# A four-layer graph network on one core: the attention's weighting of the values as one block per graph, full-width turning of the maxima, and the blocks placed anew

**Profile.** One profiled execution on the slowest core, in us unless ns is written; L12 is line 12 of the kernel. 1 busy time (PEld: TensorE's weight loads), 2 busy tenths in 40 slices (PEclk: granted clock), 3 DMA queues, 4 the chain that ended last, 5 costly groups with the idle time before them and its releaser, 6 DMA issues.

```text
span 912.4 us, 23531 instructions
## 1 busy us (share of the span) xinstructions
PE 837.2 (92%) x6360; PEld 654.0 (72%) x6360; DVE 737.0 (81%) x3093; ACT 735.0 (81%) x1793; POOL 491.4 (54%) x1129
## 2 busy tenths in 40 slices
PE   3478999999999999999999999999999999998753
PEld 2346677787777877877877778787778777776542
DVE  4646788999988989989999988899999998866541
ACT  1135788999998998988998989999889989888652
POOL 3224566556656556565566565565655665444311
PEclk9569999999999999999999999999999999999885
DMA  4432222222222232322122222332232211100000
GB/s 121 100 92 72 70 70 77 75 56 76 63 68 66 59 77 77 78 77 77 54 68 75 65 66 61 76 77 77 77 77 54 77 58 38 37 8 7 6 7 11
DMA packets 91538, 57.63 MB, mean 63 GB/s; under 512 B 10897, under 2 KB 87185, under 8 KB 91409
## 3 DMA queue, kind: packets, MB, share of 16 engines
q1 hardware_dynamic: 90016, 55.29, 22.8%
q10 hardware_dynamic: 1392, 0.85, 0.3%
HBM read 39.07 MB, written 16.78 MB: 61 GB/s over the span
## 4 chain that ended last, share of the span: by engine, by line
PE 74%; DVE 9%; issue 7%; DMA 3%; SPq 2%; ACT 2%; POOL 2%; DVEq 0%; POOLq 0%; ACTq 0%
PE small L1149 11%; PE small L1407 10%; PE small L1381 8%; PE small L1343 6%; PE small L1331 6%; PE st_ps L1282 5%; PE s_ps L1254 5%; PE o_ps L1298 5%; PE st_ps L1284 5%; PE small L1231 3%; DVE u_rel L1042 2%; DVE e_gat L1018 2%; DVE masked L938 2%; PE small L1357 2%; PE small L1320 2%
## 5 line engine op out<-in xcount | busy, mean ns | idle before, releaser
L938 DVE CUSTOM_DVE_ANT_0 masked<-s_ps,pen 128x256 bf16<-128x256 f32 x512 | 192.0, 417 | 12.7 <-PE s_ps L1254 12.7
L653 ACT ACTIVATE pT<-st_ps 128x512 f32<-128x512 f32 x256 | 145.1, 596 | 17.4 <-PE st_ps L1284 17.2
L1381 PE MATMUL small<-hT_rel,hTa 128*128 128x256 f32 x512 | 135.0, 387 | 1.7 <-ACT vals_gat L706 1.0
L1042 DVE COPY_PREDICATED u_rel<-rel_is,small 128x512 f32<-128x512 uint16 x128 | 93.6, 731 | 26.1 <-PE small L1381 24.1
L1254 PE MATMUL s_ps<-ks,qs 96*128 96x256 bf16 x512 | 95.4, 280 | 8.0 <-DMA ks<-scratch_dram 6.4
L1284 PE MATMUL st_ps<-qs,ks 98*128 98x256 bf16 x512 | 99.4, 275 | 0.0
L1282 PE MATMUL st_ps<-pen,identb 128*128 128x512 bf16 x256 | 99.2, 387 | 0.0
L1381 PEld LDWEIGHTS small<-hT_rel,hTa 128*128 128x128 f32 x512 | 88.7, 193 | 11.9 <-DVE u_rel L1042 1.8
L1018 DVE CUSTOM_DVE_ANT_0 e_gat<-u_gat,pen 128x256 f32<-128x256 f32 x128 | 70.1, 584 | 11.1 <-ACT u_gat L719 11.1
L1298 PE MATMUL o_ps<-pT,v_aug 128*32 128x256 f32 x1024 | 76.2, 392 | 1.0 <-ACT pT L653 1.0
L1284 PEld LDWEIGHTS st_ps<-qs,ks 98*128 98x128 bf16 x512 | 50.9, 99 | 34.7 <-issue 1.9
(11 more groups left out here) (157 smaller groups left out, 2216.9 us busy)
## 6 DMA issues: line engine op xcount, KB each, us to landing
scratch_dram<-parts SPq DMA_DIRECT2D x32, 384.0 KB, 2.4
qs<-scratch_dram SPq DMA_DIRECT2D x192, 64.0 KB, 2.9
ks<-scratch_dram SPq DMA_DIRECT2D x192, 64.0 KB, 3.0
adj_i<-in_adj_dram SPq DMA_DIRECT2D x32, 256.0 KB, 2.8
x<-in_x_dram SPq DMA_DIRECT2D x32, 128.0 KB, 2.7
out_dram<-x SPq DMA_DIRECT2D x32, 128.0 KB, 2.6
w_in<-in_L_gnn_W_dram ACTq DMA_DIRECT2D x2, 256.0 KB, 5.7
qs<-mT SPq DMA_DIRECT2D x32, 8.0 KB
```

The costliest lines, as they stand in the source:

```text
L653: act.activation(pT[:, s % 4], st_ps[:, s % 2], ACT.Exp, scale=QK_SCALE).then_inc(exp_done, 1)
L938: ins = dve.tensor_tensor_reduce(masked[:, t, i], s_ps[:, t, i], pen0[:, g.place(R_PEN0), t], -1.0, -LOWEST, ALU.add, ALU.min, mx[:, g.pla ...
L1042: dve.copy_predicated(u_t["rel"][:, g.place(R_U)], rel_is[:, r], bank(use)[:, :].rearrange("p (t n) -> p t n", t=T)).then_inc(rel_picked, 1)
L1381: ins = pe.matmul(bank(use)[:, t * N:(t + 1) * N], hTa[:, r, t * P:(t + 1) * P], hT_t["rel"][:, g.place(2)], start=True, stop=True)
```

**Starting point.**

| quantity | value |
|---|---|
| median of 3 runs | 917.6 us (915.77 to 917.79) |
| profiled execution | 914.22 us, span 912.4 us, granted clock 0.954 |
| busy in the span | TensorE 837.2 us (92%), VectorE 737.0 (81%), ScalarE 735.0 (81%), GpSimd 491.4 (54%) |
| TensorE busy by stretch | 0 to 100 us: 64.05; 300 to 500: 198.86; 850 to 912.4: 31.65 |
| one iteration in the steady part | 25.06 us (maxima turned at 453.41 and at 503.55 us, two iterations apart) |
| `weigh_values` on TensorE | 1,024 instructions, 32 per graph: blocks of 16, 8 and 8 |
| pair of 128x128 f32 transposes | 0.22 us from its start to the next block's (512.70 to 512.92 us) |

**Reference program.**

```python
h = jnp.maximum(_layernorm(x), 0.0)
# layer 0: attention over the symmetric adjacency, 8 heads of 16, then a feed-forward part
q, k, v = heads(h @ Wqkv.T + bqkv)
scores = jnp.einsum('bhqd,bhkd->bhqk', q * scale, k)
scores = jnp.where(allowed[:, None], scores, -jnp.inf)
attn = jax.nn.softmax(scores, axis=-1)
ctx = jnp.einsum('bhqk,bhkd->bhqd', attn, v)
y = _layernorm(h + ctx @ Wo.T + bo, ln1_g, ln1_b)
y = _layernorm(y + relu(y @ W1.T + b1) @ W2.T + b2, ln2_g, ln2_b)
x = x + y
# layer 1: graph attention (leaky logits, softmax, values); layer 2: four scores picked by
# the adjacency's value, softmax, rows; layer 3: graph attention and elu
x = x + layer(jnp.maximum(_layernorm(x), 0.0), adj)      # three times
```

**Modification.** All 16 products of the weighting are issued as one block per graph, after the eighth exponent chunk; the ring of exponent chunks has 12 places in place of 4. The maxima's high and low parts lie in a tile of 128 columns whose rest is zero, and the transpose turns all 128. Every engine's list is arranged anew and begins at another place in the cycle, so most lags are one less and 40 iterations are run; the rings of stacked queries and keys and of the values have 3 places in place of 4. The inputs of two transposed weights share the memory of the hidden activations. The lists of TensorE's blocks are shown whole; those of SyncE, GpSimd, ScalarE and VectorE are rearranged in the same way and are left out, as is the table of banks.

```diff
-FIRST, LAST = 0, 9
-
-
-R_X0, R_ADJ, R_X0B, R_H0B, R_PEN0, R_STACK, R_V = 2, 8, 6, 4, 4, 4, 4
+FIRST, LAST = 0, 8
+
+
+R_X0, R_ADJ, R_X0B, R_H0B, R_PEN0, R_STACK, R_V = 2, 8, 6, 4, 4, 3, 3
+R_PT = 12
...
-        w1_in = sb("w1_in", [P, FT, P])
-        w2_in = sb("w2_in", [P, FT, P])
...
-        mneg = sb("mneg", [P, 2, T, 2, HEADS], BF16)
+        mneg = sb("mneg", [P, 2, T, P], BF16)
         mT = sb("mT", [2 * HEADS, 2, N], BF16)
-        pT = sb("pT", [P, 4, 2, N])
+        pT = sb("pT", [P, R_PT, 2, N])
...
+        w1_in = hid[:, 0, :, 0:P]
+        w2_in = hid[:, 0, :, P:2 * P]
...
-                    act.wait_ge(pv_done, g.past(R_V, 4))
+                    act.wait_ge(pv_done, g.past(R_V))
...
                 act.wait_ge(st_filled, g.part(8, s + 1))
-                if g.has(1) or s >= 4:
-                    act.wait_ge(pv_done, g.part(4, s // 2 - 1))
-                act.activation(pT[:, s % 4], st_ps[:, s % 2], ACT.Exp, scale=QK_SCALE).then_inc(exp_done, 1)
+                n = 8 * g.k + s
+                if n >= R_PT:
+                    act.wait_ge(pv_done, (n - R_PT) // 8 + 1)
+                act.activation(pT[:, n % R_PT], st_ps[:, s % 2], ACT.Exp, scale=QK_SCALE).then_inc(exp_done, 1)
 
             def copy_o(g):
                 if g is None:
                     return
...
-                act.wait_ge(pv_done, g.done(4))
+                act.wait_ge(pv_done, g.done())
...
+            dve.memset(mneg[:], 0.0)
...
-                dve.tensor_scalar(mneg[:, v, :, 0], mx[:, v], 1.0, None, ALU.mult).then_inc(mneg_hi_done, 1)
+                dve.tensor_scalar(mneg[:, v, :, 0:HEADS], mx[:, v], 1.0, None, ALU.mult).then_inc(mneg_hi_done, 1)
                 dve.wait_ge(mneg_hi_done, g.done())
-                dve.tensor_tensor(mneg[:, v, :, 1], mx[:, v], mneg[:, v, :, 0], ALU.subtract).then_inc(mneg_done, 1)
+                dve.tensor_tensor(mneg[:, v, :, HEADS:2 * HEADS], mx[:, v], mneg[:, v, :, 0:HEADS], ALU.subtract)\
+                    .then_inc(mneg_done, 1)
...
-                    ins = pe.transpose(bank("neg_max")[0:2 * HEADS, :].bitcast(BF16)[:, t * P:(t + 1) * P],
-                                       mneg[:, g.place(2), t].rearrange("p a h -> p (a h)"), identb[:])
+                    ins = pe.transpose(bank("neg_max")[:, :].bitcast(BF16)[:, t * P:(t + 1) * P],
+                                       mneg[:, g.place(2), t], identb[:])
...
-            def weigh_values(g, q):
-                if g is None:
-                    return
-                half, t = q // 2, q % 2
-                pe.wait_ge(exp_done, g.part(8, 2 * q + 2))
-                if q == 0:
-                    if g.has(1):
-                        pe.wait_ge(o_copied, g.past(1))
-                    pe.wait_ge(emptied["v"], g.done())
-                for j in range(4):
-                    ins = pe.matmul(o_ps[32 * j:32 * j + 32, half], v_aug[:, g.place(R_V), t, 4 * half + j],
-                                    pT[:, (2 * q + j // 2) % 4, j % 2], start=(t == 0), stop=(t == T - 1),
-                                    skip_group_check=True)
+            def weigh_values(g):
+                if g is None:
+                    return
+                pe.wait_ge(exp_done, g.done(8))
+                if g.has(1):
+                    pe.wait_ge(o_copied, g.past(1))
+                pe.wait_ge(emptied["v"], g.done())
+                for half in range(2):
+                    for t in range(T):
+                        for j in range(4):
+                            n = 8 * g.k + 4 * half + 2 * t + j // 2
+                            ins = pe.matmul(o_ps[32 * j:32 * j + 32, half], v_aug[:, g.place(R_V), t, 4 * half + j],
+                                            pT[:, n % R_PT, j % 2], start=(t == 0), stop=(t == T - 1),
+                                            skip_group_check=True)
                 ins.then_inc(pv_done, 1)
...
             def iteration(at):
-                hidden(at(6), 1)
-                hidden(at(6), 0)
-                layer_out("gat3", at(9))
-                probs("gat1", at(7))
-                ffn_out(at(6))
-                neg_max(at(4))
-                layer_out("gat1", at(7))
-                probs("rel", at(8))
-                turned_chunk(at(5), 6)
-                turned_chunk(at(5), 7)
-                late_weights(at(3))
-                layer_out("rel", at(8))
-                turn_rows("front_turned", "front", at(2))
-                weigh_values(at(5), 2)
-                weigh_values(at(5), 3)
-                adj_both(at(2))
-                scores_chunk(at(3), 0)
-                scores_chunk(at(3), 1)
-                turned_chunk(at(4), 0)
-                turned_chunk(at(4), 1)
-                o_turned(at(5))
-                turn_rows("rel_turned", "rel", at(7))
-                qk(at(2))
-                scores_chunk(at(3), 2)
-                turned_chunk(at(4), 2)
-                scores_chunk(at(3), 3)
-                turn_rows("ctx_turned", "ctx", at(5))
-                turn_rows("gat3_turned", "gat3", at(8))
-                weigh_values(at(4), 0)
-                turned_chunk(at(4), 3)
-                gat_values(3, at(8))
-                attn_out(at(5))
-                v_rows(at(2))
-                scores_chunk(at(3), 4)
-                rel_scores(at(7), 0)
-                gat_logits(3, at(8))
-                turned_chunk(at(4), 4)
-                weigh_values(at(4), 1)
-                turn_rows("gat1_turned", "gat1", at(6))
-                scores_chunk(at(3), 5)
-                rel_scores(at(7), 1)
-                gat_values(1, at(6))
-                rel_scores(at(7), 2)
                 gat_logits(1, at(6))
                 rel_scores(at(7), 3)
+                turn_rows("tail_turned", "ln1", at(5))
+                turned_chunk(at(4), 5)
                 scores_chunk(at(3), 6)
-                turn_rows("tail_turned", "ln1", at(5))
                 probs("gat3", at(8))
                 scores_chunk(at(3), 7)
-                turned_chunk(at(4), 5)
+                hidden(at(5), 1)
+                hidden(at(5), 0)
+                layer_out("gat3", at(8))
+                turned_chunk(at(4), 6)
+                probs("gat1", at(6))
+                ffn_out(at(5))
+                turned_chunk(at(4), 7)
+                probs("rel", at(7))
+                neg_max(at(3))
+                layer_out("gat1", at(6))
+                layer_out("rel", at(7))
+                weigh_values(at(4))
+                turn_rows("front_turned", "front", at(1))
+                adj_both(at(1))
+                scores_chunk(at(2), 0)
+                turned_chunk(at(3), 0)
+                scores_chunk(at(2), 1)
+                turned_chunk(at(3), 1)
+                o_turned(at(4))
+                turn_rows("rel_turned", "rel", at(6))
+                qk(at(1))
+                scores_chunk(at(2), 2)
+                v_rows(at(1))
+                turn_rows("gat3_turned", "gat3", at(7))
+                turned_chunk(at(3), 2)
+                turned_chunk(at(3), 3)
+                turn_rows("ctx_turned", "ctx", at(4))
+                scores_chunk(at(2), 3)
+                scores_chunk(at(2), 4)
+                gat_values(3, at(7))
+                attn_out(at(4))
+                rel_scores(at(6), 0)
+                turn_rows("gat1_turned", "gat1", at(5))
+                gat_logits(3, at(7))
+                scores_chunk(at(2), 5)
+                turned_chunk(at(3), 4)
+                gat_values(1, at(5))
+                rel_scores(at(6), 1)
+                rel_scores(at(6), 2)
+                late_weights(at(1))
```

More of the change, by code:

```diff
@@ L29 @@
 USES = (
-    ("hidden1", 6, 1), ("hidden0", 6, 0), ("gat3_out", 9, 2), ("gat1_probs", 7, 1), ("ffn_out", 6, 0),
-    ("neg_max", 4, 2), ("gat1_out", 7, 1), ("rel_probs", 8, 0), ("rel_out", 8, 2), ("front_turned", 2, 1),
-    ("adj_both", 2, 0), ("o_turned", 5, 2), ("rel_turned", 7, 0), ("qk", 2, 1), ("ctx_turned", 5, 0),
[4 rows of a table removed]
+    ("gat1_logits", 6, 1), ("rel_scores3", 7, 2), ("tail_turned", 5, 0), ("gat3_probs", 8, 1),
+    ("hidden1", 5, 0), ("hidden0", 5, 1), ("gat3_out", 8, 2), ("gat1_probs", 6, 0), ("ffn_out", 5, 1),
+    ("rel_probs", 7, 2), ("neg_max", 3, 1), ("gat1_out", 6, 0), ("rel_out", 7, 2), ("front_turned", 1, 1),
+    ("adj_both", 1, 2), ("o_turned", 4, 0), ("rel_turned", 6, 2), ("qk", 1, 1), ("v", 1, 2),
+    ("gat3_turned", 7, 0), ("ctx_turned", 4, 0), ("gat3_values", 7, 1), ("attn_out", 4, 2),
+    ("rel_scores0", 6, 0), ("gat1_turned", 5, 2), ("gat3_logits", 7, 1), ("gat1_values", 5, 0),
+    ("rel_scores1", 6, 2), ("rel_scores2", 6, 0),
 )
@@ L368, in iteration @@
             def iteration(at):
+                stack_max(at(3))
                 load_adj(at(0))
[L370 to L374, removed]
+                store(at(8))
+                load_x(at(0))
+                store_parts(at(1))
+                restack(at(1))
```

(132 more changed lines are left out.)

**Estimate beforehand.** TensorE was taken to bound the steady part; 0.46 us (weighting) plus 0.2 us (maxima) gave 0.66 of 25.06 us per graph, 19 us over some 29 graphs, with 1 us given back: 899.5 us, range 892 to 911.

**Outcome.** New time over old: 0.9691, so faster.

The changed kernel takes 887.67 us (median of 4 runs, 887.06 to 891.38) against 916.85 us for the kernel before (median of 4, the three runs told above and one more): a ratio of 0.9691, 95% interval 0.9661 to 0.9720, or 29.2 us less. The forecast was 899.5 us with a range down to 892: the direction was right, the size too small.

A forecast was written before the change was run, and what follows sets the result against it.

The forecast's parts named there:

- The bound: Steady part: TensorE sets the time, busy 198.86 of 200 us, with about 9% slack to the next bound.
- Taking away narrow blocks: Weighting: two of a graph's three blocks go, each costing 0.23 us beside its products, saving 0.46 us per graph.
- The full-width maxima: Maxima's two transposes: 0.21 us becomes about 0.11 with 128 columns, and the gap in front goes: 0.2 us per graph.
- All else keeps its time, less 1 us for new waits: Rest of the kernel: moves by one whole iteration, fill and drain keep their length; re-placed blocks' waits cost 1 us.
- The number of iterations: Part that TensorE bounds: the 0.66 us saving counts over some 29 graphs, 19 us.
- The rival: Later weighting block or new order leaves TensorE waiting for exponent chunks: 1 us per graph, time 930 us; chance 0.10.

**Why the prediction was too small.**

**The bound, right.** The step said that TensorE sets the time in the steady part. It was busy 198.86 of 200 us before and 199.98 after, and the steady iteration went from 25.06 to 24.00 us.

**Taking away narrow blocks, the right mechanism, sized 0.1 us short.** The step gave 0.46 us for two weighting blocks that go. Start to start, the three blocks held 1.01 + 0.57 + 0.57 = 2.15 us and the one holds 1.87, so 0.28 us; and 0.09 us of gap in front of each of the three went, less 0.01, as the one block stands behind an output product that takes 0.98 us where it took 0.97 before. Together 0.55 us. The price of an edge depends on its neighbour: with the three blocks put between the output products close by, the kernel took 909.90 us and 24.69 us per iteration, 0.69 us more for two blocks, of which 0.07 was a small wait and 0.62 the blocks and their edges.

**The full-width maxima, right.** The step gave 0.2 us. With only the 16-column turning put back, the iteration was 24.24 us and the time 895.27 us: 0.24 us and 7.6 us. In the place that the pair had before, the timelines give 0.28 us: 0.10 in the pair, 0.14 ahead of it and 0.04 behind.

**"All else keeps its time, less 1 us for new waits", the step that failed.** The forecast let every other block keep its time and gave back 1 us over the whole run for new waits. The steady part had a wait of 0.31 us per iteration in it, which the share of busy time hid: the logits of the first graph attention waited for VectorE to empty the PSUM bank of a score product. The changed kernel gives them another bank. With the banks exchanged so that the logits wait for VectorE again, 0.23 us came back in front of them (the kernel took 904.50 us in all, most of the rest by another wait of 0.40 us that the exchange made). Small gaps of 0.10 us went too (ahead of an output product 0.06, in the logits 0.04), and two new ones of 0.09 and 0.10 us came, both right behind VectorE's emptying of the bank of another score product. All else so gave 0.22 us per iteration, about 5 us over the 24 steady ones, where the forecast had it cost 1 us.

The sum per iteration is 0.55 + 0.28 + 0.31 + 0.10 - 0.19 = 1.05 us, against 1.06 measured and 0.66 forecast. So the main cause of the 29.2 us is the fixed cost of narrow tiles, 0.83 of 1.06 us per iteration by the two timelines; the new places and banks brought the other 0.22. Putting the narrow maxima and the three close blocks back into the changed kernel costs 0.24 and 0.69 us, 0.93 in all.

**The number of iterations, near by luck.** The forecast multiplied by 29 iterations and let filling and draining keep their length; 29.2 us over 1.06 us is 27.5. In the profiled executions the 24 iterations between the sixth turning of the maxima and the thirtieth give 25.2 us; the filling costs 2.4 us more than before (the sixth turning at 155.05 in place of 152.62 us), and from the thirtieth to the end both take 158.2 us. That makes 22.8 us, the difference of the two spans (912.4 and 889.6). The profiled execution of the changed kernel, at 891.38 us, was the slowest of its four, and that of before, at 914.22, was 2.6 us under the median, so the medians lie 6 us further apart than the spans.

**The rival, more real than its chance said.** The prediction feared that the new order would leave TensorE waiting, at a chance of 0.10. It did so for only 0.19 us per iteration, because places, banks and tiles fit each other. The tile changes alone, in the old places and banks, with the larger ring of exponents and the smaller rings of the change, took 929.11 us, 1.25% slower than the kernel before: TensorE's fixed cost per iteration fell by some 0.7 us, yet the iteration grew from 25.06 to 25.39 us, with TensorE busy 194.08 of 200 us and 0.77 us of wait where 0.31 had been, for the same work of VectorE. The new places with narrow maxima and three blocks, two of them early, took 935.58 us. That choice of places is itself bad: with the three blocks close together instead, and the narrow maxima added, the estimate is 909.90 + 7.6 = 917.5 us, about the 916.85 of the kernel before; that kernel was not run. So the new places alone are worth little by this estimate, and the tile changes in the old places lose: the 29.2 us needed both. Which list's order makes the longer waits in the old places is argued from one chain (VectorE empties the bank only behind two masked maxima in its list) and wasn't isolated.

**What to carry to other kernels.**

On a TensorE that is busy all the time, count the changes of output tile and price each from the distance between starts in the timeline, in front of the block, in it and behind it; busy time doesn't show them. A share of 99% busy is no proof that an engine waits for nothing: compare how long like blocks hold it, look at the list of waits of the weight loads too, and ask of each block who used its PSUM bank last. And when static lists of five engines are fitted to each other, a saving taken in one list alone can turn into a loss, so the places and banks have to be found anew with it.

**What the hardware showed.**

- A block of 32-column products cost 0.14 us beside its products (0.57 us for 8 instructions, 1.00 for 16, 1.87 for 32), 0.09 us more in front of it behind transposes; two 128x129 output blocks that got narrow blocks on both sides held 0.14 and 0.11 us more. Two bf16 transposes to 16 columns cost 0.24 us more than two to 128.
- The cost has a mark in the trace: the weight load at either edge begins within 0.01 us of its product (513.22 and 513.23; 513.79 and 513.80), where those between like tiles begin 0.11 us ahead. The mark isn't peculiar to tiles: behind a wait for a PSUM bank the load begins with its product too (482.66 and 482.66, the bank free at 482.61).
- One microsecond per iteration was worth some 27.5 to 33 us of time over the 32 graphs: 7.6 us for 0.24, 16.8 for 0.58, 22.2 for 0.69, 41.5 for 1.26, and 29.2 for the 1.06 of the change.
